# Prologue and main block of layer 0 in one block, and the next batch's first row with the last chunk

**Profile.** How to read it: one execution, slowest core, us unless ns; L and a number is a source line. 1 busy time by engine, 2 the same in 40 slices (tenths; PEclk the granted TensorE clock), 3 DMA queues, 4 the chain that set the end, 5 groups by cost and what they waited for, 6 DMA issues and landing times. The chain is left out here.

```text
span 3655.0 us, 39406 instructions
## 1 busy us (share of the span) xinstructions
PE 3379.1 (92%) x10888; PEld 1745.8 (48%) x10888; DVE 2861.8 (78%) x4107; ACT 2382.7 (65%) x4138; POOL 2345.9 (64%) x1557
## 2 busy tenths in 40 slices
PE   5885799999999999999999999997898999999999
PEld 4432234334343344434334343442346877767787
DVE  4469999999999978999999999999744345566532
ACT  1357888888888767888888888887625555443211
POOL 0139999999999978998999999999830001112111
PEclk7897899999999999999999999999998999999999
DMA  7244455655556544555555555555533223356654
GB/s 288 83 146 118 107 139 147 168 139 151 143 148 165 139 122 127 149 151 145 162 140 147 149 146 162 141 150 152 141 92 103 64 89 108 113 196 209 209 198 153
DMA packets 217179, 529.93 MB, mean 145 GB/s; under 512 B 24744, under 2 KB 45928, under 8 KB 214016
## 3 DMA queue, kind: packets, MB, share of 16 engines
q1 hardware_dynamic: 173952, 376.39, 32.6%
q0 software_dynamic: 43008, 151.02, 18.7%
HBM read 346.17 MB, written 80.48 MB: 117 GB/s over the span
## 5 line engine op out<-in xcount | busy, mean ns | idle before, releaser
L574 PE MATMUL p_in<-xn,win_v 128*128 128x512 f32 (+1 forms) x2304 | 1060.5, 609 | 114.1 <-ACT halo L771 76.2
L590 PE MATMUL p_op<-uy,wout_ring 128*128 128x512 f32 x2160 | 985.9, 605 | 32.6 <-DVE x_res L1012 32.5
L977 DVE TENSOR_TENSOR_SCAN p_da<-p_da,state,g_ring 128x512 f32<-128x512 f32 x672 | 827.4, 1277 | 90.4 <-ACT p_da L730 56.9
L949 POOL TENSOR_TENSOR g_ring<-du,B_bc 128x2048 f32<-128x2048 f32 x192 | 870.6, 4535 | 16.3 <-DMA B_bc<-bc_scratch 1.4
L998 DVE SCALAR_TENSOR_TENSOR p_cv<-win_v,conv_w,p_cv 128x512 f32<-128x512 f32 x960 | 722.7, 753 | 86.8 <-ACT p_cv L826 65.8
L574 PEld LDWEIGHTS p_in<-xn,win_v 128*128 128x128 f32 x2304 | 441.0, 197 | 688.7 <-issue 688.7
L590 PEld LDWEIGHTS p_op<-uy,wout_ring 128*128 128x128 f32 x2160 | 400.9, 192 | 607.5 <-issue 542.4
L730 ACT ACTIVATE p_da<-delta,A 128x512 f32<-128x512 f32 x768 | 499.4, 682 | 12.5 <-ACT state L735 0.2
L983 DVE TENSOR_TENSOR g_ring<-p_da,C_bc 128x512 f32<-128x512 f32 x768 | 486.8, 675 | 0.0
L1429 PE MATMUL banks<-x_split,w_split 128*128 128x512 f32 x1152 | 459.6, 399 | 10.6 <-DVE x_split L1632 5.3
L1431 PE MATMUL banks<-x_split,w_split 128*128 128x512 f32 x1152 | 451.3, 392 | 0.0
(11 more groups left out here) (232 smaller groups left out, 4106.6 us busy)
## 6 DMA issues: line engine op xcount, KB each, us to landing
g_ring<-g_ring POOLq DMA_DIRECT2D x192, 512.0 KB, 5.2
win_v<-in_win SPq DMA_DIRECT2D x192, 384.0 KB, 3.1
wout_ring<-wout_scratch SPq DMA_DIRECT2D x184, 384.0 KB, 3.8
x_ring<-x_scratch SPq DMA_DIRECT2D x192, 256.0 KB, 2.7
q_scratch<-q_ring POOLq DMA_DIRECT2D x96, 256.0 KB, 2.5
x_split<-q_scratch SPq DMA_DIRECT2D x96, 256.0 KB, 3.4
out<-x_ring POOLq DMA_DIRECT2D x96, 256.0 KB, 2.9
x_res<-in_x SPq DMA_DIRECT2D x90, 256.0 KB, 4.1
```

Of the source, the lines that this page charges most:

```text
L574: last = nc.tensor.matmul(p_in[:, 0:n], WR[:, i % NW, t, :], XN[:, t, off:off + n], start=(t == 0), stop=(t == XT - 1))
L590: last = nc.tensor.matmul(p_op[:], OR[:, e % NO, k - h * HALF, :], ucol(c * K + k), start=(k == 0), stop=(k == K - 1))
L949: nc.gpsimd.tensor_tensor(G[:, i % NG], DU[:].unsqueeze(1).broadcast_to([P, NS, N]), BB[:], ALU.mult).then_inc(s_dbu, 1)
L977: nc.vector.tensor_tensor_scan(bank, bank, G[:, i % NG, n, :], init, ALU.mult, ALU.add)\
```

**Timings so far.**

| | before |
|---|---|
| time, median of 3 runs | 3658.22 us (3657.16 to 3665.43) |
| profiled execution: time, span | 3656.83 us, 3655.0 us |
| TensorE busy (PE) | 3379.1 us, 92% |
| VectorE busy (DVE) | 2861.8 us, 78% |
| ScalarE busy (ACT) | 2382.7 us, 65% |
| GpSimd busy (POOL) | 2345.9 us, 64% |
| mean granted TensorE clock | 0.967 |

**Reference program.**

```python
# layer 0; DI = 1536, DSTATE = 4, R = 48; tokens L = 64 * 64
h = _gn(x)                                   # group norm: 32 groups, over the whole image
xs = (tokens of h) @ in_proj_w.T             # 768 -> 1536
xs = silu(conv3x3(xs, depthwise) + conv_b)   # needs the rows above and below
dt, Bs, Cs = split(xs @ x_proj_w.T)
delta = softplus(dt @ dt_w + dt_b)
state[l] = exp(delta * A)[l] * state[l-1] + (delta * u)[l] * Bs[l]   # scan over tokens
y = sum over states (state * Cs) + D * u
y = (y - mean) / sqrt(var + 1e-5) * ln_g + ln_b                      # over the 1536 channels
x = x + y @ out_proj_w.T
# layer 1: group norm, x @ W_qkv, a token-statistics attention, @ W_out, residual
```

**Patch.**

- There is no separate prologue block. Its work stands at the head of the main block's instruction streams and no barrier follows; its tiles lie in buffers that the main block uses later (x in four stages, w_out in columns 18 to 35 of the `uy` ring).
- w_out is loaded first. Its column means are a product of w_out with ln_g / DI, so ScalarE's scaling is gone; centring is one scalar_tensor_tensor per half of a block, in the slots 4 to 15, and the stores follow one slot later, in twelve pieces.
- The bias products of three of the six output tiles stay ahead of slot 0; the others stand in the slots 1 to 3.
- The first chunk of x is normalised in six pieces, and `first_row` begins with the first. The raw x of chunk 1 is loaded early to another buffer.
- `first_row` writes bank p_ln; in the first two chunks the in-projection alternates between the banks p_in and p_op.
- The last chunk of the first image (chunk 7) takes the next image's first row along as its last 64 columns (512 columns, before 448). Chunk 8 takes this row from the halo and has no `first_row`.
- Where a slot has one pair of delta tiles outside of the fold, its product goes ahead of the in-projection, and in one such slot of each chunk the softplus goes ahead of the evacuation.

```diff
-        with ExitStack() as c0:
-            ...
-            with nc.Block() as block:
-                ...                      # the prologue: its own block
...
+        WT = UY[:, 18:36, :].rearrange("p c n -> p (c n)").rearrange("p (k m) -> p k m", k=K)
+        XRAW = G[:].rearrange("p g s n -> p (g s) n")
+        swap, lngd = XD[:, 0:P], XD[:, P:P + K]
...
+        def stage0(t):
+            return (UY[:, 0:8, :], UY[:, 8:16, :], XRAW[:, 0:8, :], BC[:])[t % 4]
+        def bank_in(i):
+            return p_op if i < 2 * K and i % 2 else p_in
+        def joint(c):
+            return c % CPB == CPB - 1 and c < CL
...
+            if joint(c):
+                eng.dma_start(XN[:, :, N - W:N], XTR[c // CPB + 1, :, :, 0:W]).then_inc(s_xin, 16)
...  (SyncE)
+                sp.dma_start(colt[:], g["cols"]).then_inc(s_wol, 16)
+                sp.dma_start(WT, g["wout"]).then_inc(s_wol, 16)
+                sp.dma_start(stage0(0).rearrange("p c n -> p (c n)"), XTR[0, :, 0, :]).then_inc(s_xs[0], 16)
...
+                for t in range(1, XT):
+                    wait(sp, s_st, NB * (t - 3))
+                    sp.dma_start(stage0(t).rearrange("p c n -> p (c n)"), XTR[0, :, t, :]).then_inc(s_xs[t % 4], 16)
+                load_x(sp, 0)
...
+                sp.wait_ge(s_st, 3 * NB)
+                sp.dma_start(XRAW[:, 0:XT, 0:hi - lo], XTR[0, :, :, lo:hi]).then_inc(s_xsl, 16)
...
+                    if 0 <= S - S_CEN - 1 < K:
+                        k = S - S_CEN - 1
+                        sp.wait_ge(s_set, SET_B + 2 * (k + 1))
+                        sp.dma_start(WSTORE[:, k], WT[:, k, :].rearrange("p (m q) -> p m q", q=P)).then_inc(s_wol, 16)
...  (TensorE)
-                        last = nc.tensor.matmul(p_in[:, 0:W], WR[:, i % NW, t, :], XN[:, t, 0:W],
+                        if i == 0:
+                            pe.wait_ge(s_xn, t + 1)
+                        last = nc.tensor.matmul(p_ln[:, 0:W], WR[:, i % NW, t, :], XN[:, t, 0:W],
...
-                    wait(pe, s_vev, i)
-                    wait(pe, s_hout, houts(i - 1))
-                    off = 0
-                    if c % CPB == 0:
-                        off = W
-                        pe.wait_ge(s_rowev, first_rows(i))
-                    n = hi - lo - off
+                    wait(pe, s_vev, same_bank(i) + 1)
+                    wait(pe, s_hout, houts(same_bank(i)))
+                    off = W if c == 0 else 0
+                    n = N if joint(c) else hi - lo - off
...
+                for h in range(2):
+                    for k in range(K):
+                        last = nc.tensor.matmul(p_da[:, h, 0:H2], lngd[:, k:k + 1].broadcast_to([P, P]),
+                                                WT[:, k, h * H2:(h + 1) * H2], start=(k == 0), stop=(k == K - 1))
+                    last.then_inc(s_opl, 1)
+                bias_products(range(XT - len(S_BM)))
+                pe.wait_ge(s_xll, PAR)
+                norm0_tensor(0, 0, 0)
...
-                    within = new is not None and (new // K) % CPB > 0
+                    within = new is not None and new >= K
...
+                    if len(pairs) == 1 and not inside:
+                        delta_pair(pairs[0], S)
...
+                    if S in S_BM:
+                        m = XT - len(S_BM) + S_BM.index(S)
+                        bias_products((m,))
...  (ScalarE)
+                    if c == 0:
+                        act.wait_ge(s_xin, 16)
+                        for t in range(XT):
+                            nc.scalar.activation(o[:, t], o[:, t], ACT.Identity, bias=gbi[:, 0:1], scale=gsc[:, 0:1])\
+                              .then_inc(s_xn, 1)
+                        return
...
+                    if c > 0 and k == 0:
+                        act.wait_ge(s_hout, houts(i - K))
+                        nc.scalar.activation(VS[:, i % NV, 1, 1:1 + W], HA[:, j, 1], ACT.Copy).then_inc(s_hin, 1)
...
+                    if len(pairs) == 1 and S % 4 == 1:
+                        nc.scalar.preload_act_table_set(SPSET)
+                        softplus(pairs[0])
+                        softplus(pairs[0] + 1)
+                        nc.scalar.preload_act_table_set(EXPSET)
+                        pairs = []
...  (VectorE)
+                for t in range(XT):
+                    vec.wait_ge(s_xs[t % 4], 16 * (t // 4 + 1))
+                    for q in range(NB):
+                        nc.vector.bn_stats(stats1[:, t * NB + q, :], stage0(t)[:, q, :]).then_inc(s_st, 1)
...
+                    if 0 <= S - S_CEN < K:
+                        k = S - S_CEN
+                        if k == 0:
+                            vec.wait_ge(s_opl, BM)
+                            nc.vector.tensor_copy(bm[:], p_dt[:, 1, 0:XT]).then_inc(s_set, 1)
+                        for h in range(2):
+                            o = WT[:, k, h * H2:(h + 1) * H2]
+                            nc.vector.scalar_tensor_tensor(o, o, lng[:, k:k + 1], p_da[:, h, 0:H2],
+                                                           ALU.mult, ALU.subtract).then_inc(s_set, 1)
```

More of the change, by code:

```diff
@@ L291, in layer0 @@
+        H2 = C // 2
+        NB = T // 512
         NW, NO, NV, NX, NG, ND = 2, 2, 3, 2, 3, 5
@@ L299, in layer0 @@
         UY = sb("uy", [P, NU, N])
-        BB = sb("B_bc", [P, NS, N])
-        CB = sb("C_bc", [P, NS, N])
+        BC = sb("bc", [P, 2 * NS, N])
+        BB, CB = BC[:, 0:NS, :], BC[:, NS:2 * NS, :]
         XN = sb("xn", [P, XT, N + W])
@@ L334, in layer0 @@
          s_ns2, s_y, s_sq, s_ln, s_ls, s_rsb, s_e2, s_var, s_vare, s_lv, s_rs0, s_nt,
-         s_rstd, s_op, s_ov, s_bn, s_pad, s_zero, s_oa, s_xe, s_xf, s_ct, s_conv) = (sem("q_" + n) for n in (
+         s_rstd, s_op, s_ov, s_bn, s_zero, s_oa, s_xe, s_xf, s_ct, s_conv) = (sem("q_" + n) for n in (
              "xn inp row rowev vev hin hout tap0 tap silu xp xd dt delta du dbu da "
-             "scan scp cm skip ns2 y sq ln ls rsb e2 var vare lv rs0 nt rstd op ov bn pad "
+             "scan scp cm skip ns2 y sq ln ls rsb e2 var vare lv rs0 nt rstd op ov bn "
              "zero oa xe xf ct conv").split())
@@ L350, in layer0 @@
         s_wol, s_opl, s_xll, s_xsl = sem("q_wol"), sem("q_opl"), sem("q_xll"), sem("q_xsl")
+        s_set = sem("q_set")
+        WT = UY[:, 18:36, :].rearrange("p c n -> p (c n)").rearrange("p (k m) -> p k m", k=K)
+        WSTORE = woc_d.rearrange("m p k q -> p k m q")
+        XRAW = G[:].rearrange("p g s n -> p (g s) n")
+        swap, lngd = XD[:, 0:P], XD[:, P:P + K]
+        dtw2 = g["dtw"].rearrange("r (j two p) -> two r j p", two=2, p=P)
+        params = [(At[:], g["alog"]), (cwt[:], g["cw"]), (quad[:], g["quad_d"]), (fold[:], g["ident_d"]), (ident0[:], g["ident_d"]),
+                  (swap[0:64, :], g["ident_d"][64:P, :]), (swap[64:P, :], g["ident_d"][0:64, :]),
+                  (dtt[0:R, :].rearrange("r (j p) -> r j p", p=P), dtw2[0]),
+                  (dtt[64:64 + R, :].rearrange("r (j p) -> r j p", p=P), dtw2[1])]
+        PAR = 16 * (len(params) + 1)
+        WIN = 32
+        WST = WIN + 16 * K
+        SET_X, SET_C, SET_L, SET_F, SET_B = 1, 6, 7, 8, 9
+        S_CEN = 4
+        PM, BM = 2, 3
+        S_BM = (1, 2, 3)
+        NX0 = XT - 1
         WOA = XN[:].rearrange("p t n -> p (t n)")[:, 0:2 * K * P].rearrange("p (m k q) -> p m k q", m=2, k=K)
@@ L390, in stage, with xs_count, same_bank, joints @@
             return UY[:, NU - 4 + n % 4, :]
+        def stage0(t):
+            return (UY[:, 0:8, :], UY[:, 8:16, :], XRAW[:, 0:8, :], BC[:])[t % 4]
+        def xs_count(n):
+            return n // 4 + 1 + (2 if n % 4 < XT - 4 else 1)
+        def bank_in(i):
+            return p_op if i < 2 * K and i % 2 else p_in
+        def same_bank(i):
+            return i - 2 if i <= 2 * K else i - 1
+        norm0_vector, norm0_tensor, norm0_scalar = group_norm_scale(
+            nc.vector, nc.tensor, nc.scalar, nc, (s_gv, s_gp, s_ga), stats1[:], CPB * XT, gtmp, p_op, quad[:],
+            1e-5, gsc[:, 0:1], gbi[:, 0:1])
         def houts(i):
-            if i < 0:
-                return 0
-            b, r = divmod(i, CPB * K)
-            return b * (CPB - 1) * K + min(r + 1, (CPB - 1) * K)
+            return max(min(i + 1, NT - K), 0)
         def hins(i):
-            b, r = divmod(i, CPB * K)
-            return b * (CPB - 1) * K + max(r - K + 1, 0)
+            return max(i + 1 - K, 0)
         def zeros(i):
             b, r = divmod(i, CPB * K)
-            return 2 * NV * b + min(r + 1, NV) + min(max(r + 1 - (CPB - 1) * K, 0), NV)
+            return 1 + 2 * NV * b + min(r + 1, NV) + min(max(r + 1 - (CPB - 1) * K, 0), NV)
         def first_rows(i):
-            b, r = divmod(i, CPB * K)
-            return b * K + min(r + 1, K)
+            return min(i + 1, K)
         def cols_of(c):
             k = c % CPB
-            lo = 0 if k == 0 else (ROWS * k + 1) * W
+            lo = 0 if c == 0 else (ROWS * k + 1) * W
             hi = T if k == CPB - 1 else (ROWS * (k + 1) + 1) * W
```

(150 more changed lines are left out.)

42 lines of the change are left out of this document (21 added, 21 removed).

**Forecast.** Bounds taken: the chain up to the first product, TensorE with single-bank waits in chunk 0, TensorE again in chunk 8. Gains 32 + 12 + 5 + 11 = 60 us gave 3598 us, range 3574 to 3626.

**Outcome.** Faster: a run takes 2.3% less time than it did.

| | before | after |
|---|---|---|
| time, median | 3659.45 us (3657.16 to 3665.43, 4 runs) | 3575.86 us (3572.78 to 3578.45, 4 runs) |
| ratio after / before | | 0.9769, 95% interval 0.9752 to 0.9786 |
| profiled execution: time, span | 3656.83 us, 3655.0 us | 3577.93 us, 3576.1 us |
| busy: TensorE, VectorE, ScalarE, GpSimd | 92%, 78%, 65%, 64% | 94%, 80%, 67%, 66% |
| mean granted TensorE clock | 0.967 | 0.971 |

The kernel is 2.3% faster, 83.6 us by the medians. The busy times of VectorE, ScalarE and GpSimd changed by under 5 us each, TensorE's fell by 34 us and its idle time by 45 us (275.9 to 231.0).

The account below looks back on a forecast made before the run.

Parts of the forecast that it names:

- The prologue (32 us): Ahead of the first product: statistics run without a stop, x already there; first product near 63 instead of 95.20 us, gaining 32.
- Chunk 0 and the wait ahead of chunk 1 (12 + 5 us): Ramp: 12 us net gain in chunk 0's twelve slots; the 8.11 us ahead of chunk 1 shrink by 5.
- the step that two banks remove them: Chunk 0: two banks remove the 1.5 us of waits on the single bank in each slot.
- The slot of 9.6 us: Chunk 0, before: twelve slots of 9.6 us each, holding 1.52 and 5.39 us of products and 1.5 us of bank waits.
- The bias products were priced at 14 us: Chunk 0: half of the bias products come back, 72 of 0.193 us, costing 14 us.
- The 5 us ahead of chunk 1: The 8.11 us ahead of chunk 1 shrink by 5, as its x is already on chip.
- The second image (net 11 us): Chunk 8: TensorE binds; twelve first rows of 1.52 us go, 18 us; after VectorE's limit and chunk 7's cost, net 11.
- That VectorE then binds: Chunk 8: with the first rows gone from TensorE (97% busy), VectorE (88%) becomes the limit.
- The feared stall: Every chunk: SyncE waiting on centring and the earlier softplus stall TensorE some 5 us, 80 over 16 chunks; slower: 0.04.

**Why the prediction was right in direction, and 22 us short.**

Predicted were 3598 us, in a range from 3574 to 3626, from a prologue 32 us shorter, 12 us in chunk 0, 5 us ahead of chunk 1 and 11 us at the second image. Measured were 3575.86 us, against 3659.45 before: inside the range, but under 2 us from its lower end.

**The main cause of the measured gain** is waiting and serial work that was removed in three places, by the two traces: 33.9 us ahead of the first product, 16.7 us from there to chunk 1, and 32.1 us in chunk 8, where putting the separate first rows back alone brought 28.8 us of that chunk and 28.5 us of the kernel's time back. For the other two places the cause is read from the traces; of the prologue only the early loads were tested alone, and holding them back cost the kernel 5.6 us.

**The prologue (32 us) was right, in part by luck:** the first product came at 61.26 us, where about 63 was said, instead of 95.20. The prediction let the group norm's statistics start at 26.59 us as before and run without a stop; they started at 20.24 us and waited 5.2 us for x on the way, and the two nearly cancel. The parts of the gain are the statistics without the centring between them (15.3 us), the group norm without bias products ahead of it (4.9), and no barrier, load and whole normalisation behind it (13.8). With the loads of the first chunk of x and of the first weights held back, the first product came 7.2 us later and chunk 1 7.3.

**Chunk 0 and the wait ahead of chunk 1 (12 + 5 us) came out at 16.7, by other terms, so the nearness of the sum is luck.** From its first product to its last in-projection, chunk 0 took 97.9 us instead of 115.3, a gain of 17.4. TensorE's idle time there fell from 16.7 to 0.3 us, and its busy time stayed nearly the same, 97.6 instead of 98.6 us.

- The waits for ScalarE, 11.1 and 5.6 us by the list of TensorE's waits, did go. But the step that two banks remove them failed: with one bank for the in-projection again the kernel took 3575.94 us, no difference. What is left as the cause is the own bank of the first row, whose product of 1.45 us runs while ScalarE empties the other bank; no run took that bank away in chunk 0, so this is argued.
- The slot of 9.6 us held more than the 1.52, 5.39 and 1.5 us that the prediction named: 1.2 us of it were left unexplained. Eight of the twelve in-projections of chunk 0 before took 7.07 us or more, not 5.39, about 14 us in all; the granted clock was 0.86 from 140 to 212 us. After, the slots without bias products take 6.49 us at a granted clock of 1.00.
- The bias products were priced at 14 us and took 14.8, also by luck: three slots with them last 34.2 us where three without last 19.5, but the products themselves are 8.2 us of it (24 in 2.73 us, 0.11 us each and not 0.193), and most of the rest is the slower products behind them. The clock that came back in the other slots paid for them, which is why busy time did not grow.
- The 5 us ahead of chunk 1 were wrong: that wait stayed (8.83 us, 8.11 before). Before, the normalisation of chunk 1 waited 3.42 us for the load of x. After, x was there, but ScalarE reached it only at 166.86 us, behind its work on the last tiles of chunk 0; VectorE, which these tiles also pass through, was busy for 10.4 of the last 10.8 us before chunk 1, in which TensorE worked for 1.9. The bank waits that came back with one bank, 4.1 us, fell mostly into this wait.

**The second image (net 11 us) is the step that missed by most; it gave 30.3** (32.1 in chunk 8, less 1.8 in chunk 7). The prediction took a window of 100 us in which TensorE was 97% busy and concluded that only the products' own time could go, 12 x 1.52 = 18 us, of which VectorE as the next limit and the wider chunk 7 would take 7 back. Three things were wrong in that:

- The window was not the chunk. Over the whole of chunk 8 TensorE was idle for 12.5 us, 9.1 us of it ahead of the window, where the fold waited 4.01 us for ScalarE.
- The cost of a first row was the chain more than the product. With the same products added and nobody waiting for them, the chunk grew by 13.3 us; with the real ones, by 28.8. The difference, 15.5 us, is 9.0 us of TensorE waiting for ScalarE (0.49 us in most slots, 2.43 at the fold) and 6.6 us in which the same instructions ran longer, at a mean granted clock of 0.97 instead of 1.00.
- That VectorE then binds is not shown, and TensorE at least binds with it: both are 97% busy in chunk 8 after, and when the products alone were added, 15.5 us of busy TensorE, only 2.2 us of them fell into idle time. Chunk 7, with an eighth more columns, takes 151.9 us, like most other chunks: 1.8 us more than before and 0.5 more than with the first rows put back, and not up to 8.

On a busy share as evidence, the Trainium skill's page "Perfetto Trace Analysis", section "Identifying the Most-Contended Engine", says that the occupancy of matmuls is a poor measure of how near a kernel is to its bound. The traces agree as far as they go: TensorE was busy for 93% of chunk 8 before and for 97% of it after, and the chunk became a sixth shorter. Of the 32.1 us, 23.8 were busy time, of products that went and of products at the lower clock.

**The feared stall did not come.** Later loads behind the centring, or the softplus ahead of the evacuation, were to cost some 5 us a chunk; the chunks 3 to 6 take 607.3 us after and 607.8 before.

**What to carry to other kernels.**

When a small product shares a bank with a large one and another engine must empty it in between, price the whole chain, product, evacuation, next product, and what the same engine does at its later waits, not only the product. Read the stretch from its first to its last tile, and compare its length with an ordinary one: chunk 8 was 32 us longer than its neighbours, and that difference was the gain. Add up the parts of a slot and compare the sum with its length: what is left over, 1.2 us in chunk 0, was the clock. A wait on a bank need not take a second large bank: here the kernel lost nothing without it, while the small product had a bank of its own.

**What the runs showed of the hardware.**

**A wait on TensorE can cost more than its length.** With separate first rows in chunk 8 put back, the fold's two instructions, after 2.43 us of idle time, took 2.08 us; after no idle time, in the kernel after, they took 1.02 us. The first is the lower of the two levels of the clock (1.2 and 2.4 GHz), the second the upper. The Trainium skill's page "TensorE: Matmul & The Clock Gate", section "What's actually happening", states that the array's clock is gated to half when the engine has been idle and opened when it has been busy; the trace agrees, with 0.89 as the granted clock of the 30 us around that wait. Not every wait did this: with one bank for the in-projection, a wait of 2.21 us was followed by an in-projection of 5.39 us, the full speed. And in chunk 0 before, the granted clock was 0.86 from 140 to 212 us although no wait there was longer than 1.1 us; its first slots, from 107.3 to 132.3 us, ran at 1.00 with waits of nearly the same length. What sets the two apart stays open.

**The clock also fell while TensorE was busy without a gap, in products one column wide.** Windows of the kernel after, from the first bias products in the ramp to the next slot without them, and behind it:

```profile
79.36:113.60 34.24, 34.24 (x145) 22.15 (x144) 18.83 (x29) 8.85 (x18) 6.42 (x6) 0.80 0.24 81
113.60:159.19 45.59, 45.59 (x171) 25.22 (x171) 41.31 (x63) 29.38 (x48) 16.45 (x13) 1.00 0.65 202
```

TensorE is busy for all of either stretch, and its granted clock is 0.80 in the first. The in-projections behind such bias products took 6.71 to 7.82 us instead of 5.37. So three groups of 2.73 us cost 14.8 us together. In the prologue before, 27.6 us of such products without a gap ran at a mean granted clock of 0.56.
